# A macaron block on one core: the rows gathered late are added in two halves, one Mamba step later

### What does this kernel compute?

```python
def moe(x):                      # 8 experts, 128 -> 512 -> 128, the best 2 for each row
    g = softmax(x @ Wg + bg)
    h = relu(einsum('btc,ech->bteh', x, W1) + b1)
    o = einsum('bteh,ehc->btec', h, W2) + b2
    s, i = top_k(g, 2)
    return sum(take(o, i) * softmax(s)[..., None], axis=2)

def mamba_block(x):              # 4 heads of 64, state of 128, convolution over 4 rows
    h = mamba2(rmsnorm(x)) + x   # in_proj, conv, SiLU, chunked scan, gated rmsnorm, out_proj
    hn = rmsnorm(h)
    return (silu(hn @ gate.T) * (hn @ up.T)) @ down.T + h

x = x + 0.5 * moe(layernorm(x))
x = x + mamba_block(layernorm(x))
x = x + 0.5 * moe(layernorm(x))
```

### What does the change do?

The six additions leave the end of steps 0 to 5. In steps 1 to 6 DVE now adds the rows gathered in the step before, in two halves. The first pass over the four tiles (`w == 0`) stands after `sums` and ahead of `rates`. The second pass, with the statistics of the four tiles, stands ahead of `finish`, the final addition of block k-3; steps 1 and 2 have no `finish`.

```diff
+            def add_late(q, w):
+
+                c = 2
+                ts = range(GTILES * q, GTILES * (q + 1))
+                if w == 0:
+                    dve.wait_ge(gathered_last[q], 2 * DMAS * GTILES)
+                for t in ts:
+                    xrow = X[:, BEGIN[c] + t, :]
+                    last = dve.scalar_tensor_tensor(xrow, last_rows(c, t)[:, w, :], wtop[c][:, w, t:t + 1], xrow,
+                                                    ALU.mult, ALU.add)
+                    if w == 0:
+                        own.mark(last)
+                    else:
+                        last.then_inc(combined, 1)
+                if w == 1:
+                    dve.wait_ge(combined, BEGIN[c] + ts[-1] + 1)
+                    stats(BEGIN[c] + ts[0], len(ts))
+
@@ step of DVE
                     sums(k)
                 if third:
                     chain(3, 10)
+                adds = 0 <= k - 1 - FIRST < SIZE[2] // GTILES
+                if adds:
+                    add_late(k - 1 - FIRST, 0)
                 if now:
                     rates(k, u)
                     mask(k, 0)
@@
                 if k == QUADS + 2:
                     chain(4, 1)
                     chain(4, 2)
+                if adds:
+                    dve.wait_ge(o_dve, own.base + own.n)
+                    add_late(k - 1 - FIRST, 1)
                 if back3:
                     finish(k - 3, v)
                     finished_stats(k - 3)
@@
                 if ahead:
                     conv(n, v, 2)
-                if 0 <= k - FIRST < SIZE[2] // GTILES:
-                    add_last(2, k - FIRST)
                 if k == -1:
                     norms(BEGIN[1], SIZE[1])
```

### What does the profiler show before the change?

One profiled execution on the slowest core, in us unless ns is written; L12 is line 12 of the kernel. 1 busy time (PEld: TensorE's weight loads), 2 busy tenths in 40 slices (PEclk: granted clock), 3 DMA queues, 4 the chain that ended last, 5 costly groups with the idle time before them and its releaser, 6 DMA issues. The chain is left out here.

```text
span 1428.0 us, 32306 instructions
## 1 busy us (share of the span) xinstructions
PE 1273.4 (89%) x8731; PEld 1073.1 (75%) x8732; DVE 986.3 (69%) x3045; ACT 842.4 (59%) x2127; POOL 760.9 (53%) x1111
## 2 busy tenths in 40 slices
PE   4499999999778899899999999989888999999990
PEld 4499999999655566666667777666666899999990
DVE  7744554677577788898888778898645746445664
ACT  4355666666555555665667766656464566666660
POOL 0776657274155655565444334337571373677765
PEclk9999999999988899999999999999999999999995
DMA  9553334343100000000000000001111243443445
GB/s 344 228 173 107 104 110 120 88 124 105 31 16 16 16 11 8 14 16 2 1 1 1 2 1 1 1 1 40 52 45 43 82 120 89 113 123 118 121 107 166
DMA packets 119333, 101.97 MB, mean 71 GB/s; under 512 B 13600, under 2 KB 107808, under 8 KB 118688
## 3 DMA queue, kind: packets, MB, share of 16 engines
q1 hardware_dynamic: 102816, 66.82, 15.4%
q0 software_dynamic: 16384, 33.59, 7.8%
HBM read 49.50 MB, written 50.86 MB: 70 GB/s over the span
## 5 line engine op out<-in xcount | busy, mean ns | idle before, releaser
L458 POOL DMA_INDIRECT xs<-arena,pos x256 | 247.4, 966 | 166.3 <-DVE pos L1626 90.2
L470 POOL DMA_INDIRECT arena<-ys,pos x256 | 246.3, 962 | 146.4 <-issue 76.0
L1120 PE MATMUL bank<-arena 128*128 128x128 f32 x2432 | 298.6, 276 | 2.5 <-ACT arena L727 2.5
L1145 PE MATMUL bank<-W,arena 128*128 x2432 | 297.9, 276 | 1.7 <-DVE arena L1694 1.7
L1120 PEld LDWEIGHTS bank<-arena 128*128 128x128 f32 x2432 | 285.4, 193 | 3.8 <-ACT arena L727 3.8
L1145 PEld LDWEIGHTS bank<-W,arena 128*128 128x128 f32 x2432 | 285.0, 193 | 2.0 <-issue 1.9
L1694 DVE TENSOR_SCALAR arena<-bank,arena 128x128 f32<-128x128 f32 x608 | 171.2, 344 | 143.6 <-PE bank L1120 103.7
L736 ACT ACTIVATE arena<-W 128x516 f32 x304 | 177.2, 641 | 66.9 <-ACT arena L742 31.3
L742 ACT ACTIVATE arena<-bank,arena 128x128 f32<-128x128 f32 x608 | 172.5, 374 | 1.3 <-PE bank L1120 1.3
L727 ACT ACTIVATE arena<-bank 128x256 f32<-128x256 f32 (+1 forms) x152 | 62.1, 408 | 160.8 <-PE bank L1104 125.6
L1714 DVE TENSOR_TENSOR arena<-bank,B 128x128 f32<-128x128 f32 x304 | 73.9, 285 | 73.3 <-PE bank L1145 67.3
(11 more groups left out here) (286 smaller groups left out, 2346.4 us busy)
## 6 DMA issues: line engine op xcount, KB each, us to landing
arena<-xs SPq DMA_DIRECT2D x152, 128.0 KB
ys<-arena SPq DMA_DIRECT2D x152, 128.0 KB
W<-w2p SPq DMA_DIRECT2D x2, 2048.0 KB, 10.7
xs<-arena SPq DMA_DIRECT2D x1, 4096.0 KB, 28.9
xs<-arena,pos POOLq DMA_INDIRECT x256, 2.2
arena<-ys,pos POOLq DMA_INDIRECT x256, 2.5
xs<-arena SPq DMA_DIRECT2D x1, 3584.0 KB, 14.0
out<-X SPq DMA_DIRECT2D x6, 512.0 KB, 6.8
```

The source lines that it names most:

```text
L458: pool.indirect_dma_start(out=xs[c], out_offset=bass.IndirectOffsetOnAxis(ap=pos[g][:, w, t:t + 1], axis=0), in_=xn_tile(c, t), in_offset= ...
L470: pool.indirect_dma_start(out=rows[:, w, :], out_offset=None, in_=ys[c], in_offset=bass.IndirectOffsetOnAxis(ap=pos[c % GROUPS][:, w, t:t ...
L1120: last = pe.matmul(psHid[par][a][:, h * P:(h + 1) * P], w1c[2 * r + a][:, h * P:(h + 1) * P], xT[par][:, a * P:(a + 1) * P], start=True, s ...
L1145: last = pe.matmul(psOut[par][:, a * P:(a + 1) * P], Hh[par][:, h, a * P:(a + 1) * P], W2[:, ds(e[a], 1), h, :], start=(h == 0), stop=(h = ...
```

### How long did it take before?

| what | before |
| --- | --- |
| median of 3 runs | 1431.51 us (1430.77 to 1433.86) |
| profiled execution, its own time | 1429.81 us |
| its span | 1428.0 us |
| granted TensorE clock, mean | 0.973 |
| PE busy | 1273.4 us, 89% |
| DVE busy | 986.3 us, 69% |
| ACT busy | 842.4 us, 59% |
| POOL busy | 760.9 us, 53% |

### What happened to the run time?

New time over old: 0.9911, so faster.

| what | before | after |
| --- | --- | --- |
| median (5 runs each, taken together) | 1431.59 us (1430.77 to 1433.86) | 1418.20 us (1415.78 to 1424.94) |
| ratio after / before | | 0.9911, 95% interval 0.9893 to 0.9928 |
| profiled execution, its own time | 1429.81 us | 1419.23 us |
| its span | 1428.0 us | 1417.4 us |
| granted TensorE clock, mean | 0.973 | 0.971 |

The kernel is 13.4 us faster by the medians (interval of the ratio: 10 to 15 us) and 10.6 us faster in the two profiled executions. I had said 5.5 us.

A forecast was written before the change was run, and what follows sets the result against it. PE, nearly always busy, was taken to lose time to a chain held up by DVE's additions; 4 us from three full steps plus 1.5 us from steps 0 to 2 gave 5.5 us, so 1426 us, range 1420 to 1431.5.

The forecast's parts named there:

- the mechanism: Mamba steps: DVE's additions at step ends, about 3.1 us at step 3, hold up the chain PE loses time to.
- their heads have no final addition whose wait could hide the second half; I take 0.5 us each, 1.5 us: Steps 0 to 2: less work in the pipeline, DVE holds PE up there too; gain 0.5 us each, 1.5 us.
- 2 us won at each tail and 0.7 us paid at each head: Steps 3 to 5: about 2 us gained per end, 0.7 us paid at the next start; net about 1.3 us each.
- the chain I named: End of step 3: additions delay DVE's gated product, ACT idles 2.62 us for it, then PE idles 1.49 us for ACT.
- The first half fits into the 1.52 us in which DVE waited for ACT and costs nothing: Start of the next step: the first pass, 1.13 us, hides in DVE's 1.52 us wait ahead of the rates.
- The way to the other side: Second half delays each step's first output; six heads pay 2 us, ends return one: about 1437 us; slower by over 0.2%: 0.10.

### Why was the prediction wrong?

The direction and the mechanism were right, and the size was less than half of it: 5.5 us foretold, 13.4 us measured.

**The main cause.** DVE's additions stood where DVE had no wait, at the end of six steps whose turn DVE paces, and they now stand inside waits that DVE had anyway. That is shown by two runs: with the additions left out altogether the kernel took 1416.9 us, only 1.3 us less than the changed kernel's 1418.2 us (about 4 us less by steps 3 to 6 of the two traces, where PE still waits 3.3 us for its bank), against 1431.6 us with the old place; and with the whole addition put at the start of the next step, but ahead of the third product of the gated layer, for which PE then waited 1.87 us in each full step, it took 1429.3 us, almost the old time. The whole gain is no luck of the clock: at a mean granted clock of 0.974 to 0.976 the kernel before took 1429.0 to 1429.5 us and the changed one 1415.8 to 1418.2 us.

**The step that failed: "their heads have no final addition whose wait could hide the second half; I take 0.5 us each, 1.5 us".** This was said of steps 0 to 2. With only these three additions moved the kernel took 1423.7 us, 7.2 us less than before (5 to 6 us at an equal granted clock). The third of them moves into step 3, which has a final addition, and PE paid 0.78 us there. Steps 1 and 2 indeed have none, but DVE waits at the same place for something else, for PE's product that the first output reads. The timeline of DVE at the start of step 1 in the kernel before shows both waits:

```profile
441.77 0.17 DVE L1902 TENSOR_TENSOR arena<-arena 128x16 f32<-128x16 f32 x1 [1.49 <-ACT arena L874]
...
446.57 0.42 DVE L1923 TENSOR_TENSOR arena<-bank,arena 128x256 f32<-128x256 f32 x1 [3.02 <-PE bank L1303]
```

1.49 us ahead of the rates and 3.02 us ahead of the first output, more than the 1.13 us of the first pass and the 2.0 us of the second with its statistics. After the change the same stretch reads:

```profile
437.24 1.13 DVE L1754 SCALAR_TENSOR_TENSOR X<-arena,wtop,X 128x128 f32<-128x128 f32 x4
439.16 0.18 DVE L1920 TENSOR_TENSOR arena<-arena 128x16 f32<-128x16 f32 x1 [0.79 <-ACT arena L874]
...
440.87 1.13 DVE L1754 SCALAR_TENSOR_TENSOR X<-arena,wtop,X 128x128 f32<-128x128 f32 x4
442.03 0.87 DVE L1514 BATCH_NORM_STATS2 st<-X 128x6 f32<-128x128 f32 x4
443.78 0.42 DVE L1941 TENSOR_TENSOR arena<-bank,arena 128x256 f32<-128x256 f32 x1 [0.88 <-DVE st L1514]
```

So these two heads were free as far as the traces show, and the relief of the tails stayed. In the first tail the additions took 1.91 + 1.14 + 0.87 = 3.9 us, not the 3.1 us of a full step. The rows I went by were of steps 3 and 4; steps 0 to 2 had not been read for DVE's waits, and their size was set without a row. A second thing had no term at all: up to step 3 PE's waits shrank from 25.9 to 23.9 us, while its busy time for the same products shrank from 112.7 to 108.7 us. 2.3 us of these 4 are the clock's, for PE worked 26.3 us at half clock before and 21.7 us after; the rest is open. The busy time was as short (108.7 to 109.7 us) in each of the four kernels with these additions moved or left out. Whether the shorter waits brought the clock back, no run here shows.

**The full steps were sized about right, the reason for them was only half of it.** I had 2 us won at each tail and 0.7 us paid at each head, 4 us in all for steps 3 to 5. With only these moved the kernel took 1426.0 us, 5.0 us less than before. At the heads of steps 4 to 6, where the sum had 0.7 us, PE waits 0.48, 0.78 and 1.27 us for its bank. But the chain I named (DVE's gated product, ACT, PE's 1.49 us) was one of two that end at nearly the same time. Exchanging the additions with that product took ACT's idle time from 2.62 to 0.41 us and PE's 1.49 us away, and the full step was as long as before, 41.36 us, because PE then waited 2.25 us for the third gated product, at the end of DVE's own row of work. Moving the additions out of the tail frees both chains; that is why the change could pay. It also takes DVE's normalising away from two long products of POOL: its eight operations took 3.34 us before and 2.13 us after, so the tail lost up to 1.2 us more than the 3.1 us of the additions.

**"The first half fits into the 1.52 us in which DVE waited for ACT and costs nothing" was right, as far as the traces show.** With both passes together ahead of the final addition PE's waits for its bank grew from 0.48 to 1.27 us to 1.96 to 2.45 us in steps 3 to 6, and the kernel took 1428.1 us; the waits explain 5.5 us of the 9.9 us between the medians, the rest is open.

**The way to the other side** (the second half delays the first output and DVE never catches up within the step) did not come: the head of step 6 is the one that paid most, 1.27 us of waiting, and it had a half-clock stretch of 3.4 us besides.

### What carries over to other kernels?

Work that an engine can do at any time belongs inside a wait of that engine, behind whatever other engines still need from it before that wait; put ahead of that, it makes them late and pushes the wait along (1429.3 us against 1418.2 us here). If the work is longer than one wait, cut it and lay the parts into two (1428.1 us with one wait used, 1418.2 us with two). And when a pipeline fills, read the waits of its first steps by themselves: here the additions of three of the six steps that changed were such, the waits beside them were others than the steady ones, and moving them brought about half of the gain. Last, split a gain into the waits and the busy time of the engine that paces: here 4 of the 5.9 us won before step 3 were not waiting saved but less busy time for the same products, 2.3 us of it by a higher granted clock.

### What did the hardware show besides?

**TensorE at half its clock after waits.** The granted clock in the Mamba steps is 1.00 or 0.50, 2.4 or 1.2 GHz, and the stretches at 0.50 last about 3.4 us or more. With the additions put one place later in the kernel before, behind the second gated product (it took 1438.9 us), more of the time was at half clock: from 382 us to step 7 the clock missing to the full one sums to 22.1 us, in the kernel before to 15.4 us, while the spans of the two profiled executions are 1432.0 and 1428.0 us. PE had four waits of 2.25 us there, one at each turn of a full step. The windows view around the ends of two of them reads (busy time and count of PE, PEld, DVE, ACT and POOL, then granted clock, DMA share, GB/s)

```profile
521.07:525.50 4.43, 3.99 (x15) 3.06 (x16) 2.00 (x8) 1.29 (x4) 1.64 (x9) 0.61 0.02 4
606.64:612.00 5.36, 5.36 (x35) 5.36 (x34) 2.32 (x7) 1.31 (x3) 2.97 (x13) 0.68 0.00 0
```

Behind the other two, at 564 and 648 us, the clock stayed at 1.00. The kernel before had four waits of PE of 1.5 to 1.8 us in the same places, and no half-clock stretch behind them. Nor was there one behind the four waits of 1.87 us with the addition at the start of the next step. With both passes together ahead of the final addition, one of the four waits of 1.96 to 2.45 us was followed by one. But waits of this length are not the whole of it: in the changed kernel a half-clock stretch began at 656.3 us, where PE's last waits had been 0.81 and 0.97 us, and 4.0 of the 6.8 us more that the slower kernel lacked were lost before step 3. Its five runs had a mean granted clock of 0.962 to 0.967, the fourteen of the kernel before beside it 0.965 to 0.974. The Trainium skill, "TensorE: Matmul & The Clock Gate", section "Part 1: The HAM clock gate", says that a gate halves the engine's clock when it has been idle and gives it back with activity. The traces agree in part, for two of the four waits of 2.25 us and none of the shorter ones of 1.5 to 1.87 us were followed by half clock; what decides between the waits that were followed by such a stretch and those that were not, no run here shows.

**DVE rows stretch when POOL works.** Eight normalising operations took 3.34 us in the kernel before, started at 555.04 us while POOL had two products in its timeline at 554.67 and 555.98 us; after the change they start before POOL's pair and took 2.13 us. The timeline of POOL and of DVE before:

```profile
554.67 1.04 POOL L589 TENSOR_TENSOR arena<-CST,arena 128x512 f32<-128x512 f32 x1 [3.96 <-PE bank L1267]
555.98 1.04 POOL L589 TENSOR_TENSOR arena<-CST,arena 128x512 f32<-128x512 f32 x1 [0.27 <-PE bank L1267]
```

```profile
555.04 3.34 DVE L1825 TENSOR_SCALAR arena<-X,mean,rs 128x128 f32<-128x128 f32 x8
```

A pass of four additions took 1.13 us at 558.98 us and 1.91 us at 597.99 us in the changed kernel; in the second case a product of POOL over 512 columns started at 598.54 us, and in the first POOL had only products of 8 columns until 560.01 us. So moving work on DVE also changed what it costs, by 0.8 to 1.2 us. The Trainium skill, "SBUF — State Buffer", section "SBUF: two separate sides", says that DVE and GpSimd share a pair of ports that one of them holds for a whole instruction, where the operation of DVE is in a two-port mode or has two inputs in SBUF and that of GpSimd reads SBUF. The additions have two such inputs, and their lengths fit that; whether the normalising runs in a two-port mode, and whether the ports are the reason in either case, no run here shows.
